# Node table made first, eight row slots, and two tiles of one group in eight copied by ScalarE and VectorE

**Profiler page.** The page is one execution under the profiler, slowest core; times in us unless marked ns, Lnnn a source line. Parts: engine busy times, 40 slices in busy tenths (PEclk is TensorE's granted clock), DMA queues, the critical chain, the costliest instruction groups (busy, mean ns, idle before and its releaser), DMA issues.

```text
span 2081.6 us, 32559 instructions
## 1 busy us (share of the span) xinstructions
PE 1582.6 (76%) x7556; PEld 885.2 (43%) x7556; DVE 1263.8 (61%) x6935; ACT 764.6 (37%) x1453; POOL 1502.1 (72%) x1594
## 2 busy tenths in 40 slices
PE   3678887777777777777787777777777777877788
PEld 2344444444444444344444444443444434434445
DVE  6677765666666555565556556565565555556555
ACT  5535443444443333333333333333333333333333
POOL 7567777777777777777777777777777777777712
PEclk9789989989989988988889889888888898888889
DMA  9322222222222222222222222222222222222101
GB/s 220 91 55 58 57 56 52 51 51 52 56 52 51 51 52 51 53 56 51 52 52 56 52 51 51 52 56 51 52 51 56 52 51 52 52 51 57 43 17 47
DMA packets 168271, 118.15 MB, mean 57 GB/s; under 512 B 30481, under 2 KB 141450, under 8 KB 168234
## 3 DMA queue, kind: packets, MB, share of 16 engines
q0 software_dynamic: 50048, 51.30, 12.5%
q1 hardware_dynamic: 118042, 65.85, 11.2%
q10 hardware_dynamic: 144, 0.63, 0.1%
HBM read 107.84 MB, written 6.40 MB: 55 GB/s over the span
## 4 chain that ended last, share of the span: by engine, by line
POOL 64%; issue 21%; PE 9%; DVE 2%; ACT 2%; DMA 1%; DVEq 0%; POOLq 0%; ACTq 0%
POOL hrow L400 64%; ACT hn L461 1%; PE l L916 1%; PE l L914 1%; PE agg L924 1%; PE l L1022 1%; DVE onehot L722 1%; PE l L936 1%; PE l L1029 1%; PE l L1034 1%; PE l L896 1%; PE ta L1045 1%; DVE hrow L728 1%; PE tb L1045 0%; ACT h L497 0%
## 5 line engine op out<-in xcount | busy, mean ns | idle before, releaser
L400 POOL DMA_INDIRECT hrow<-h_tab,src_tab x1500 | 1419.6, 946 | 463.8 <-issue 455.5
L722 DVE TENSOR_SCALAR onehot<-iota,dst_tab,rstd 128x64 f32<-128x64 f32 x1564 | 381.0, 336 | 0.0
L904 PE MATMUL ta<-ident,hrow 128*128 128x128 f32 x782 | 160.4, 340 | 270.7 <-DMA hrow<-h_tab,src_tab 255.7
L896 PE MATMUL l<-h,w 128*128 128x512 f32 x392 | 221.1, 646 | 151.6 <-ACT h L497 150.1
L480 ACT ACTIVATE h<-l,w 128x512 f32<-128x512 f32 x196 | 134.5, 686 | 475.7 <-PE l L916 475.7
L914 PE MATMUL l<-xT,w 128*128 128x512 f32 x392 | 285.5, 822 | 0.0
L904 PEld LDWEIGHTS ta<-ident,hrow 128*128 128x128 f32 x782 | 104.4, 167 | 424.5 <-DMA hrow<-h_tab,src_tab 394.7
L916 PE MATMUL l<-xT,w 128*128 128x512 f32 x392 | 250.8, 728 | 2.8 <-ACT xT L475 2.8
L676 DVE BATCH_NORM_STATS2 bn<-t2a 128x6 f32<-128x64 f32 x784 | 112.6, 217 | 216.0 <-PE t2a L910 216.0
L676 DVE BATCH_NORM_STATS2 bn<-t2b 128x6 f32<-128x64 f32 x780 | 112.1, 217 | 194.6 <-PE t2b L910 194.0
L924 PE MATMUL agg<-onehot,cen 128*64 128x64 f32 x3128 | 225.3, 226 | 3.6 <-DVE onehot L722 3.6
(11 more groups left out here) (155 smaller groups left out, 1601.7 us busy)
## 6 DMA issues: line engine op xcount, KB each, us to landing
arow<-in_edge_attr_dram SPq DMA_DIRECT2D x195, 256.0 KB
hrow<-h_tab,src_tab POOLq DMA_INDIRECT x1500
node_in<-zeros SPq DMA_DIRECT2D x1, 3328.0 KB, 23.7
xn<-in_x_dram SPq DMA_DIRECT2D x3, 1024.0 KB, 8.8
h_tab<-hn SPq DMA_DIRECT2D x3, 1024.0 KB
out_dram<-res SPq DMA_DIRECT2D x12, 256.0 KB, 2.1
nat<-in_src_dram SPq DMA_DIRECT2D x1, 768.0 KB
nat<-in_dst_dram SPq DMA_DIRECT2D x1, 768.0 KB
```

The source lines that it names most:

```text
L400: pool.indirect_dma_start(out=hrow[0:n, g % SLOTS, j, :], out_offset=None, in_=table, in_offset=bass.IndirectOffsetOnAxis(ap=indices(j)[0: ...
L722: last = nc.vector.tensor_scalar(onehot[:, j, q, :], iota[:, :], dst_tab[:, bass.ds(i * CPG - CPG + q // 2, 1), q % 2:q % 2 + 1], rstd[:, ...
L896: pe.matmul(ps_l2[:, 0:m], wl2[:, :], h1[:, 0:m], start=True, stop=True).then_inc(s_l2, 1)
L904: last = pe.transpose(ps_ta[:, c * P:(c + 1) * P], hrow[:, s, 2 * c:2 * c + 2, :].rearrange("p t d -> p (t d)"), ident[:, :])
```

**Old kernel.**

| what | value |
|---|---|
| time, median of 3 runs | 2085.55 us (2082.65 to 2086.16) |
| the profiled execution, time and span | 2083.39 us and 2081.6 us |
| TensorE busy | 1582.6 us (76%) |
| VectorE busy | 1263.8 us (61%) |
| ScalarE busy | 764.6 us (37%) |
| GpSimd busy | 1502.1 us (72%) |
| chain that ended last | GpSimd 64%, issue 21%, TensorE 9% |

**Task.**

```python
h = maximum(layernorm(x), 0)                        # the node table, 12500 x 64
msg = concatenate([h[src], edge_attr], axis=1)      # 200000 x 128
m = relu(msg @ w1_0 + b); m = relu(m @ w1_1 + b); m = relu(m @ w1_2 + b)
m = layernorm(m) * g1 + be1; m = m @ w1_o + b1_o    # folded into later weights by the kernel
agg = segment_sum(m, dst, N)
out = x + h + mlp(concatenate([h, agg, u]))         # a second MLP of three layers on the nodes
```

**Change tried.**

`SLOTS` goes from 4 to 8 and the raw groups (`RAWS`) from 8 to 5. The whole node table is normalized and stored ahead of the edge groups, five eighths of each piece on ScalarE and three eighths on VectorE. Node blocks are turned in groups 4 to 29, a whole block of 512 at a time, straight from `hn`. In a loop of 19 turns of eight groups (groups 35 to 186) the last group of each turn gathers six tiles instead of eight; its other 256 rows are columns of `node_in[H:P]`, copied one at a time into `xO`, whose lower half takes the odd edges (ScalarE) and whose upper half the even ones (VectorE), 19 columns in each of the seven groups before it (14 in the last). The row numbers are loaded by DMA into one partition once, and 19 at a time into registers by each engine.

```diff
-    SLOTS = 4
+    SLOTS = 8
-    RAWS = 8
-    I0 = RAWS + 1
-    I1 = I0 + PARTS
+    RAWS = 5
+    I0 = 4
+    I1 = I0 + NBE + 5
+    TURNS = (GROUPS - 3 - I1) // SLOTS
+    I2 = I1 + TURNS * SLOTS
+    COLG = I1 + SLOTS - 1
+    COLS_EACH = 19
+    for m in range(TURNS):
+        HANDED[COLG + m * SLOTS] = (TILES - 2, TILES - 1)
+    def taken(g):
+        if g < GROUPS - 1:
+            return [(j, P) for j in range(TILES) if j not in HANDED.get(g, ())]
...
             def gather(g, table, indices):
-                for j, n in enumerate(rows_of):
+                for j, n in taken(g):
                     pool.indirect_dma_start(
...
 # ScalarE
+            def edge_iter(i, k, opens, mid, nodes, after, cols=None, into_xO=False):
+                def columns(c0, c1):
+                    if cols is not None:
+                        p0, p1, m = cols
+                        for p in range(min(p0 + c0, p1), min(p0 + c1, p1)):
+                            act.activation(xO[H:P, (CPG - 1) * P + p:(CPG - 1) * P + p + 1],
+                                           node_in[H:P, bass.ds(col_rows[p - p0], 1)], ACT.Copy)
+                if cols is not None:
+                    p0, p1, m = cols
+                    act.reg_load(col_regs[0:p1 - p0], col_src[0:1, 1, bass.ds(m, 1), p0:p1])
+                    col_rows = [act.snap(r, min_val=0, max_val=N - 1) for r in col_regs[0:p1 - p0]]
+                columns(0, 5)
                 if mid:
                     act.wait_ge(s_l2, i)
                     act.activation(h2[:, 0:c], ps_l2[:, 0:c], ACT.Relu, bias=bias1[:, 2:3]).then_inc(s_h2, 1)
+                columns(5, 10)
                 if opens:
                     act.wait_ge(s_tra, i + 1)
-                    act.activation(xT[:, 0:n], ps_ta[:, 0:n], ACT.Relu).then_inc(s_xa, 1)
+                    x0, m = (xO, (CPG - 1) * P) if into_xO else (xT, n)
+                    act.activation(x0[:, 0:m], ps_ta[:, 0:m], ACT.Relu).then_inc(s_xa, 1)
+                columns(10, COLS_EACH)
                 if opens:
                     act.wait_ge(s_l0, i + 1)
...
 # VectorE, in edge_iter, after the load of the window bases and before the statistics
+                if cols is not None:
+                    p0, p1, m = cols
+                    dve.reg_load(col_regs[0:p1 - p0], col_src[0:1, 0, bass.ds(m, 1), p0:p1])
+                    col_rows = [dve.snap(r, min_val=0, max_val=N - 1) for r in col_regs[0:p1 - p0]]
+                    if p0 == 0:
+                        dve.wait_ge(s_l0, i)
+                    for p in range(p0, p1):
+                        last = nc.vector.tensor_copy(xO[0:H, (CPG - 1) * P + p:(CPG - 1) * P + p + 1],
+                                                     node_in[H:P, bass.ds(col_rows[p - p0], 1)])
+                    if p1 == P:
+                        last.then_inc(s_cold, 1)
...
 # TensorE, the group with columns
-                    for c in range(chunks_in(i)):
+                    for c in range(CPG - 1 if colled is not None else chunks_in(i)):
                         last = pe.transpose(ps_ta[:, c * P:(c + 1) * P], ...)
...
-                    pe.matmul(ps_l0[:, 0:n], wl0h[:, :], xT[:, 0:n], start=False, stop=True).then_inc(s_l0, 1)
+                    if colled is not None:
+                        pe.wait_ge(s_cold, colled)
+                    x0 = xT if colled is None else xO
+                    pe.matmul(ps_l0[:, 0:n], wl0h[:, :], x0[:, 0:n], start=False, stop=True).then_inc(s_l0, 1)
```

More of the change, by code:

```diff
@@ L55, in gnn_layer @@
     AGGW = NBE * NODES + WIN
-    NPT = HALF // 2
-    PARTS = 2 * NBE
-    RAWS = 8
-    I0 = RAWS + 1
-    I1 = I0 + PARTS
-    assert PARTS % SLOTS == 0 and (GROUPS - 3 - I1) % SLOTS == 0 and GROUPS - 3 > I1
+    RAWS = 5
[5 more added lines that the diff above has]
+    COLS_EACH = 19
     PAD = -float(1 << 22)
@@ L79, in gnn_layer, with landed @@
     TAILROWS = [min(P, (E - FULL * GROUP - c * CHUNK) // 2) for c in range(TAILC)]
+    HANDED = {}
+    for m in range(TURNS):
[3 more added lines that the diff above has]
+            return [(j, P) for j in range(TILES) if j not in HANDED.get(g, ())]
+        return [(j, TAILROWS[j // 2]) for j in range(2 * TAILC)]
+    def landed(g):
+        return 16 * sum(len(taken(h)) for h in range(g % SLOTS, g + 1, SLOTS))
     h_tab = nc.dram_tensor("h_tab", [N, H], f32).ap()
@@ L94, in gnn_layer @@
         hn = sb("hn", [P, NBE * HALF, H])
-        hs = sb("hs", [P, 2, NPT, H])
         nat = sb("nat", [P, 2, CBLK, CHUNK], i32)
-        natf = sb("natf", [P, 2, CBLK, CHUNK])
+        natf = sb("natf", [P, CBLK, CHUNK])
         base_f = sb("base_f", [P, CBLK])
@@ L104, in gnn_layer @@
         idx = sb("idx", [P, 2, TILES], i32)
+        xO = sb("xO", [P, NODES])
+        assert 2 * TURNS * P <= NBE * HALF * H
+        col_src = hn[0:1, :, :].rearrange("o a d -> o (a d)")[:, 0:2 * TURNS * P].bitcast(i32).rearrange(
+            "o (t m p) -> o t m p", t=2, p=P)
         xT = sb("xT", [P, GROUP])
@@ L139, in gnn_layer @@
         bo_all = sb("bo_all", [P, H])
-        res = sb("res", [P, 2, 2 * HALF, H])
+        res = hn[:, 0:4 * HALF, :].rearrange("p (k t) d -> p k t d", k=2)
         slow_raw = sb("slow_raw", [SLOW, H])
@@ L168, in gnn_layer @@
         s_tstat = sem("s_tstat")
-        s_hn = sem("s_hn")
+        s_hn, s_hnv = sem("s_hn"), sem("s_hnv")
+        s_colix, s_cold = sem("s_colix"), sem("s_cold")
         s_tabst = sem("s_tabst")
-        s_hs = sem("s_hs")
         s_var, s_root = sem("s_var"), sem("s_root")
@@ L225, in tiles, with tile_sources @@
         def tiles(p):
-            return XPIECES[p][0] * HALF, XPIECES[p][1] * HALF
+            t0, t1 = XPIECES[p][0] * HALF, XPIECES[p][1] * HALF
+            return t0, t0 + (t1 - t0) * 5 // 8, t1
+        def tile_sources(g, t):
+            e0 = g * GROUP + (CPG - 1) * CHUNK
+            return src[e0:e0 + TURNS * SLOTS * GROUP].rearrange("(o m e) -> o m e", o=1, e=SLOTS * GROUP)[:, :, t:CHUNK:2]
         block = ctx.enter_context(nc.Block())
@@ L300, in store_h @@
                 sp.wait_ge(s_hn, p + 1)
+                sp.wait_ge(s_hnv, p + 1)
                 if p + 1 < len(XPIECES):
@@ L311, in _ @@
             load_x(1)
-            first_attr(0)
-            load_nat(1, dst, s_natd)
             load_x(2)
@@ L317, in _ @@
                          node_tail(x)).then_inc(s_x[-1], 16)
+            load_nat(1, dst, s_natd)
+            first_attr(0)
+            first_attr(1)
+            store_h(0)
+            store_h(1)
             with nc.allow_non_contiguous_dma("one value of each chunk"):
@@ L320, in _ @@
                              dst.rearrange("(o e) -> o e", o=1)[:, 0:(REALC - 1) * CHUNK + 1:CHUNK]).then_inc(s_base, 16)
-            first_attr(1)
+            store_h(2)
+            store_h(3)
             sp.dma_start(node_in[0:H, 0:NBE * NODES].rearrange("d (b n) -> d b n", n=NODES),
@@ L324, in _ @@
             sp.dma_start(node_in[0:H, NBE * NODES:AGGW], zeros[:, 0:WIN]).then_inc(s_zeroa, 16)
[L325 to L336, removed]
+            for g in range(2, 5):
+                load_attr(g, g % 2)
+            for g in range(5, 9):
+                load_attr(g, g % 2)
+            with sp.Fori(9, 33, 2) as g:
+                load_attr(g, 1)
+                load_attr(g + 1, 0)
+            sp.wait_ge(s_xs, 2 * NBE)
+            sp.wait_ge(s_hTc, NBE)
+            with nc.allow_non_contiguous_dma("every other value"):
+                for t in range(2):
+                    sp.dma_start(col_src[0:1, t, :, :], tile_sources(COLG, t)).then_inc(s_colix, 16)
+            with sp.Fori(33, GROUPS - 2, 2) as g:
+                load_attr(g, 1)
+                load_attr(g + 1, 0)
             g = GROUPS - 1
@@ L395, in _, with gather @@
             pool.tensor_tensor(lnw[:, 2, :], lnw[:, 2, :], ident[0:H, 0:H], ALU.add).then_inc(s_const, 1)
-            def gather(g, table, rows_of, indices):
-                for j, n in enumerate(rows_of):
+            def gather(g, table, indices):
+                for j, n in taken(g):
                     pool.indirect_dma_start(
@@ L404, in _ @@
             for g in range(GROUPS):
-                rows_of = [P] * TILES if g < GROUPS - 1 else [n for n in TAILROWS for t in range(2)]
                 if g < 2:
                     pool.wait_ge(s_ix[g], 16)
-                    gather(g, x, rows_of, lambda j: idx[:, g, j:j + 1])
+                    gather(g, x, lambda j: idx[:, g, j:j + 1])
                     continue
@@ L415, in _ @@
                     pool.wait_ge(s_tra, g - SLOTS + 1)
-                gather(g, x if g < RAWS else h_tab, rows_of, lambda j: src_tab[:, g * CPG + j // 2, j % 2:j % 2 + 1])
+                gather(g, x if g < RAWS else h_tab, lambda j: src_tab[:, g * CPG + j // 2, j % 2:j % 2 + 1])
             pool.wait_ge(s_flag, 1)
@@ L428, in _ @@
                         in_offset=bass.IndirectOffsetOnAxis(ap=slow_idx[:, 0:1], axis=0)).then_inc(s_fg, 16)
```

(150 more changed lines are left out.)

**Estimate beforehand.** The prediction took GpSimd's gather queue to bound the kernel: 2085.5 us less 47 for 38 gathers and 10 at the start gave about 2028 us; 10 us of lost pace made it 2038 us, range 2022 to 2190.

**Outcome.** The kernel now needs 13.5% more time.

The changed kernel takes 2366.82 us (median of 4 runs, 2362.72 to 2367.49) against 2085.24 us before: a ratio of 1.1348, 95% interval 1.1329 to 1.1368, so it is 281.6 us slower. The profiled execution has a span of 2360.8 us against 2081.6 us.

The account below looks back on a forecast made before the run.

Parts of the forecast that it names:

- GpSimd sets the pace, and 38 fewer gathers are worth 47 us: In the 19-turn loop: GpSimd's gather queue stays the limit; 38 gathers fewer at 1.25 us save 47 us.
- the sum of 2028 us: Whole kernel: 2085.5 less 47 for gathers and 10 at the start, if GpSimd still sets the pace.
- Some 10 us gained at the start: Gather's start: eight slots remove most of 17.4 us slot waits, but from group 5 it needs the node table; 10 us gained.
- The copies are affordable: 19 one-column copies per engine: ScalarE 3.8 us, about 3 in its waits; VectorE 2 to 3 us beside 2.6 us waiting.
- so I add 10 us of lost pace: In the loop: the other engines with their added copies come close to the limit per group, so 10 us is added.
- The sum of the likeliest case: Whole kernel: GpSimd still sets the pace, about 2028 us, plus 10 us of lost pace; 2038 us predicted.
- the 9.7 us that GpSimd leaves: In the loop: GpSimd needs 77.7 us for eight groups, so the other engines must hold 9.7 us a group.
- The rival, that the registers' load grows with its count to 4 to 6 us and gives about 2300 us: ScalarE's chain, seven groups of eight: 4 to 6 us loads set a pace of about 11.5 us; slower had chance 0.43.
- the gap of 1.28 us before VectorE's statistics: VectorE's load of four row numbers stands in a gap no engine explains; the rival's evidence that loads might grow with count.

**Why the prediction was wrong.**

The prediction was 2038 us, with 0.53 for faster; the kernel took 2366.82 us. **The main cause: in seven groups of eight VectorE's instruction stream loads 19 row numbers into registers, 4.28 us where the address is no multiple of 16 bytes, with nothing of VectorE's work left to cover it.** With the numbers 20 to a load, so that every load begins at a multiple of 16 bytes, a load took 1.35 us and the kernel 2082.06 us; with the same loads of 20 begun 4 bytes further on, a load took 4.49 us and the kernel 2453.11 us. The aligned kernel is no faster than the kernel before (2084.70 us beside it): even at this price the loads and what comes with them use up the gain.

*GpSimd sets the pace, and 38 fewer gathers are worth 47 us.* Right for the gathers, no longer true of the pace. With both register loads left out, and copies from fixed addresses, GpSimd set the pace again and the kernel took 2025.26 us, close to the sum of 2028 us that the prediction made for that case (2085.5 less 47 for the gathers and 10 for the start). Two smaller errors cancelled in part there: GpSimd's last gather began 63.3 us earlier than before, 47 for the gathers and some 16 where 10 were counted, but from its end to the end of the kernel took 5 us longer (106.6 against 101.4 us), which the sum had left as it was. In the changed kernel GpSimd was 0% of the chain and waited 328.7 us for slots.

*Some 10 us gained at the start.* It shows only where GpSimd stays the limit: with both register loads left out its waits for slots fell from 17.4 us to 1.2 us, and the total beyond the 47 us is 12 us. In the changed kernel the loop of 19 turns begins 1.7 us later than before.

*The copies are affordable.* Right, as far as shown. VectorE's 19 took 2.42 us (predicted 2 to 3 us). ScalarE's stand in three parts of 0.63, 0.56 and 0.93 us, 2.1 us for an estimate of 3.8 us, since back-to-back they come every 0.093 us. In the kernel with aligned loads a turn of eight groups took 80.8 us, 8.7 us of it VectorE's loads; without them some 72 us are left for the copies, their register steps and the rest (an estimate), less than the 77.3 us that GpSimd needed with both loads left out.

*The step that failed: "so I add 10 us of lost pace".* The sum of the likeliest case gave the register loads no term at all. In one group of the changed kernel VectorE's other work, from its statistics to the end of its one-hots, took 6.1 us (1073.74 to 1079.83 us in the trace). To that come 2.4 us of copies, 4.1 us of the load (only 0.2 us of it lie under the last one-hots) and 0.7 us of register steps and issue between load and copies: 13.2 us from copies to copies, as measured, against the 9.7 us that GpSimd leaves. Not every group is so long (two loads of a turn begin aligned, and one group has none): over the loop a turn took 95.6 us against 80.1 us before.

*The rival, that the registers' load grows with its count to 4 to 6 us and gives about 2300 us.* A load of 4.28 us is what happened, with a chance of 0.43 on slower, though the prediction's range ended at 2190 us and so left out its own rival's time. That the rival's size came out near was luck, for three things in it were off. It put the load in ScalarE's chain; leaving out ScalarE's load alone gave 2384.10 us, leaving out VectorE's alone 2203.32 us, so VectorE's is the limit and ScalarE's only the next one. It let the length go by the count alone, while aligned loads of one number more took a third of the time. And its evidence was an untypical row: the gap of 1.28 us before VectorE's statistics was the first load of the run. All 196 loads of four window bases were in the trace of the kernel before, in the rows of VectorE's instruction stream:

```profile
L651 DVEq TENSOR_LOAD <-base_row x196: 339/343/1167, 74.6 to 1994.5; - x196
```

The first, at 74.6 us, took 1.17 us and the median 0.34 us. Read from the median, 0.09 us a number, a load of 19 would have come to 1.6 us (an estimate). By this estimate the gain is lost all the same: VectorE's three largest waits in the kernel before came to 697 us, or 3.6 us in each of 196 groups, and 2.4 us of copies, 0.45 us of register steps and 1.6 us of load are more than that. No row of the kernel before could show the price of an unaligned load, because its loads begin at every fourth number, at multiples of 16 bytes.

*What stays open.* With aligned loads the kernel (2082.06 us) is 57 us above the one with both loads left out and fixed addresses (2025.26 us). In it VectorE still has 8.7 us of loads a turn, the register steps, and copies that take a register's value each (0.13 us apart, against 0.06 to 0.07 us from fixed addresses). Its trace shows one thing more, which none of the runs took away: at all 18 turns' ends VectorE stood still for 1.75 to 2.26 us between the last one-hot of one turn and the first instruction of the next (1032.89 to 1034.95 us at one of them), marked "issue", 37 us in all. How the 57 us divide among these was not tried. Nor was any arrangement that keeps both the aligned loads and GpSimd's pace.

**What to carry to other kernels.**

Work handed to an engine with idle time costs that engine's instruction stream too: count register loads and address steps, which no busy share shows, and look for them in the rows of the stream when idle time is marked "issue". Lay out numbers that are loaded into registers so that each load begins at a multiple of 16 bytes; here 20 numbers to a load in place of 19 moved the time from 2366.82 to 2082.06 us, which is still only the time of the kernel before. And where a rival has a chance of two in five, the range has to reach its time.

**What the hardware showed that was not expected.**

A register load from SBUF that begins at a multiple of 16 bytes took 0.34 us for four numbers and 1.35 us for 20, about 0.27 to 0.34 us for each four; one that begins 4 bytes off took 4.49 us for 20 numbers, 0.225 us for each. Loads that begin 4, 8 or 12 bytes off were alike, at 0.225 to 0.227 us a number. A load of 19 from an aligned address took 1.80 us, which fits four fours at 0.28 us and three single numbers at 0.225 us. ScalarE's loads are alike (1.25 against 4.27 us for 20).

The Trainium skill, "Runtime: NRT & Kernel Launch", section "Instruction fetch mechanics", gives about 200 ns a register for loads from HBM, even in bulk. The unaligned loads from SBUF agree with that in size, at 225 ns; the aligned ones, at 68 to 85 ns a number, do not.
